# A graph layer on one core: magnitudes taken by ScalarE, z pairs between the first units, and another order for the last group's products, weight pairs and root

### What does this kernel compute?

```python
mask = (adj > 0).astype(x.dtype)
deg = jnp.sum(mask, axis=1, keepdims=True)
agg = mask @ x / jnp.maximum(deg, 1.0)
self_f = x @ W_self + b_self
nb_f = agg @ W_nb + b_nb
out = jnp.concatenate([self_f, nb_f], axis=-1) @ W_comb + b_comb
y = x + relu(out)
result = (y - mean(y)) / sqrt(var(y) + 1e-5)        # per row
```

### What was edited?

At the start, the eight magnitude reductions leave VectorE: ScalarE takes the absolute value of each chunk with an accumulated sum per row, a bound on the largest magnitude, and loads its table ahead of its first copy. GpSimd forms the first of the five sums of each unit (`pool_comb`), and ScalarE rounds the two uncombined blocks in one instruction instead of two. Only 12 of the 16 z pairs are made before the first unit; the other four follow units 1 to 4 of group 0. The transposing and the spreading matmul stand after z pairs 8 and 9 instead of 6 and 7, the fold of the neighbour weights moves up, and the loads are issued in another order. At the end, group 3 keeps units 4 to 7 for product-wise order: three products run over units 4 to 6 and then 7, the other four over all four units. Weight pair 0 follows product Q3, pair 1 stands in the middle of Q6, and pairs 2 and 3 are split into halves. The inverse root of group 3 is taken per pair of tiles with ScalarE's square root, a reciprocal and one Newton step. The last tile pair is normalised by VectorE and ScalarE, one tile each, and stored from two queues.

```diff
...
 WARM = 7
+AHEAD = 12
...
-            sp.wait_ge(stored, 16 * (2 * (G - 1) + 4))
+            sp.wait_ge(end_ready, 1)
+            sp.dma_start(out[H - 1, G - 1, :, T - 2:T - 1, :], z[:, tile0(G - 1, 3):tile0(G - 1, 3) + 1, :]).then_inc(stored, 16)
+            sp.wait_ge(stored, 16 * (2 * (G - 1) + 5))
...
+            for c in range(CHUNKS):
+                pool.wait_ge(x_landed[c], 16)
+            for u in range(U):
...
+                if u == 0:
+                    pool.wait_ge(b_product, 1)
+                else:
+                    pool.wait_ge(hi_ready, 2 * u)
+                    pool.wait_ge(lo_ready, 3 * u)
+                nc.gpsimd.tensor_tensor(comb[:, 0, :, :], x_sb[:, 0, kp, 0:P], x_sb[:, 1, kp, P:D],
+                                        ALU.add).then_inc(pool_comb, 1)
...
             def split_hi(u):
-                nc.scalar.activation(st[:, u, 0, 5, :, :], x_sb[:, 0, kp, 0:P], ACT.Copy, scale=scale[:]).then_inc(hi_ready, 1)
-                nc.scalar.activation(st[:, u, 0, 6, :, :], x_sb[:, 1, kp, P:D], ACT.Copy, scale=scale[:]).then_inc(hi_ready, 1)
-                act.wait_ge(comb_ready, 3 * (u + 1))
+                nc.scalar.activation(st[:, u, 0, 5:7, :, :], diagonal(u), ACT.Copy, scale=scale[:]).then_inc(hi_ready, 1)
+                act.wait_ge(comb_ready, 2 * (u + 1))
+                act.wait_ge(pool_comb, u + 1)
                 nc.scalar.activation(st[:, u, 0, 0:5, :, :], comb[:], ACT.Copy, scale=scale[:]).then_inc(hi_ready, 1)
...
+            def bound(c):
+
+                act.wait_ge(x_landed[c], 16)
+                if c >= 2:
+                    act.wait_ge(bound_done, c - 1)
+                nc.scalar.activation(z[:, 24 + 4 * (c % 2):28 + 4 * (c % 2), :],
+                                     x_sb[:, c % 2, T * (c // 2):T * (c // 2 + 1), :], ACT.Abs,
+                                     accum_out=rm8[:, c:c + 1]).then_inc(bound_done, 1)
...
+            def deviation(j):
+                act.wait_ge(mv_ready, 8 * (G - 1) + 2 * j + 2)
+                nc.scalar.activation(std[:, 2 * j:2 * j + 2], mv[:, 2 * j:2 * j + 2, 1], ACT.Sqrt,
+                                     bias=eps[:]).then_inc(std_ready, 1)
+
+            def normalise_last(j, i):
+                act.wait_ge(shift_ready, j + 1)
+                tile = z[:, tile0(G - 1, j) + i, :]
+                nc.scalar.activation(tile, tile, ACT.Identity, bias=shift[:, 2 * j + i:2 * j + i + 1],
+                                     scale=r[:, 3, 2 * j + i:2 * j + i + 1]).then_inc(o_ready, 1)
...
+            nc.scalar.activation(top[:], step_bias[:], ACT.Sigmoid, bias=step_bias[:]).then_inc(table_set, 1)
             act.wait_ge(ws_product, 1)
             nc.scalar.activation(ws[:], aux[:].rearrange("p (k n) -> p k n", k=KD), ACT.Copy).then_inc(ws_ready, 1)
+            bound(0)
+            bound(1)
+            act.wait_ge(wn_product, 1)
+            nc.scalar.activation(wn[:], q[Q6][:].rearrange("p (k n) -> p k n", k=KD), ACT.Copy).then_inc(wn_ready, 1)
+            for c in range(2, CHUNKS):
+                bound(c)
...
-            act.wait_ge(wn_product, 1)
-            nc.scalar.activation(wn[:], q[Q6][:].rearrange("p (k n) -> p k n", k=KD), ACT.Copy).then_inc(wn_ready, 1)
...
+            convert(3)
             split_hi(3)
-            convert(3)
...
+                else:
+
+                    act.wait_ge(eps_set, 1)
+                    nc.scalar.activation(std_first[:], eps[:], ACT.Sqrt, bias=eps[:]).then_inc(root_set, 1)
...
             for j in range(4):
-                for i in range(2):
-                    normalise(G - 1 + j // 2, tile0(G - 1, j) + i, 2 * j + i)
-                act.wait_ge(o_ready, 2 * T * (G - 1) + 2 * (j + 1))
-                act.dma_start(out[j // 2, G - 1, :, 2 * (j % 2):2 * (j % 2) + 2, :],
-                              z[:, tile0(G - 1, j):tile0(G - 1, j) + 2, :]).then_inc(stored, 16)
+                deviation(j)
+                if j > 0:
+                    for i in range(2):
+                        normalise_last(j - 1, i)
+                    act.wait_ge(o_ready, 2 * T * (G - 1) + 2 * j)
+                    act.dma_start(out[(j - 1) // 2, G - 1, :, 2 * ((j - 1) % 2):2 * ((j - 1) % 2) + 2, :],
+                                  z[:, tile0(G - 1, j - 1):tile0(G - 1, j - 1) + 2, :]).then_inc(stored, 16)
+            normalise_last(3, 1)
+            act.wait_ge(o_ready, 2 * T * (G - 1) + 7)
+            act.dma_start(out[H - 1, G - 1, :, T - 1:T, :], z[:, tile0(G - 1, 3) + 1:tile0(G - 1, 3) + 2, :]).then_inc(stored, 16)
...
-            def absmax(c):
-                dve.wait_ge(x_landed[c], 16)
-                nc.vector.tensor_reduce(rm8[:, c:c + 1], x_sb[:, c % 2, T * (c // 2):T * (c // 2 + 1), :], AX.XY,
-                                        ALU.max, apply_absolute_value=True).then_inc(absmax_done, 1)
...
+                if m >= AHEAD:
+                    dve.wait_ge(bound_done, CHUNKS)
...
             def combine(u):
-                    dve.wait_ge(hi_ready, 3 * u)
+                    dve.wait_ge(hi_ready, 2 * u)
                     dve.wait_ge(lo_ready, 3 * u)
-                nc.vector.tensor_tensor(comb[:, 0, :, :], x_sb[:, 0, kp, 0:P], x_sb[:, 1, kp, P:D],
-                                        ALU.add).then_inc(comb_ready, 1)
+                else:
+                    for c in range(CHUNKS):
+                        dve.wait_ge(x_landed[c], 16)
...
+            def post_last(g):
+                at = POSTS * g
                 dve.wait_ge(q_done, PRODUCTS * g + Q6 + 1)
...
+            def invert_std(j, tiles):
+                dve.wait_ge(std_ready, j + 1)
...
+                pair = slice(2 * j, 2 * j + 2)
+                nc.vector.reciprocal(r[:, 0, pair], std[:, pair]).then_inc(rstd_ready, 1)
+                dve.wait_ge(rstd_ready, 4 * j + 1)
+                nc.vector.scalar_tensor_tensor(out=r_sq[:, pair], in0=r[:, 0, pair], scalar=-0.5, in1=r[:, 0, pair],
+                                               op0=ALU.mult, op1=ALU.mult).then_inc(rstd_ready, 1)
+                dve.wait_ge(rstd_ready, 4 * j + 2)
+                nc.vector.scalar_tensor_tensor(out=r_err[:, pair], in0=mv[:, pair, 1], scalar=EPS, in1=r_sq[:, pair],
+                                               op0=ALU.add, op1=ALU.mult).then_inc(rstd_ready, 1)
+                dve.wait_ge(rstd_ready, 4 * j + 3)
+                nc.vector.scalar_tensor_tensor(out=r[:, 3, pair], in0=r_err[:, pair], scalar=1.5, in1=r[:, 0, pair],
+                                               op0=ALU.add, op1=ALU.mult).then_inc(rstd_ready, 1)
+                dve.wait_ge(rstd_ready, 4 * j + 4)
+                nc.vector.scalar_tensor_tensor(out=shift[:, tiles], in0=mv[:, tiles, 0], scalar=-1.0, in1=r[:, 3, tiles],
+                                               op0=ALU.mult, op1=ALU.mult).then_inc(shift_ready, 1)
+
...
-            absmax(0)
-            absmax(1)
...
             for m in range(6):
                 drain_z(m)
-                absmax(m + 2)
-            dve.wait_ge(absmax_done, CHUNKS)
+            combine(0)
+            drain_z(6)
+            dve.wait_ge(bound_done, CHUNKS)
             nc.vector.tensor_reduce(rm[:], rm8[:], AX.X, ALU.max).then_inc(rm_ready, 1)
-            drain_z(6)
-            combine(0)
+            drain_z(7)
...
-            drain_z(8)
+            drain_z(9)
...
-            drain_z(9)
+            drain_z(10)
             combine(1)
-            drain_z(10)
...
-            drain_z(12)
             combine(2)
-            drain_z(13)
             operands(1)
-            drain_z(14)
             split_lo(2)
-            drain_z(15)
             combine(3)
             for u in range(2, U):
                 operands(u)
+                if 3 <= u < 3 + 16 - AHEAD:
+                    drain_z(AHEAD + u - 3)
                 if u + 1 < U:
                     split_lo(u + 1)
                 if u + 2 < U:
...
             g = G - 1
             for j in range(4):
                 pre(g, j, tail_bank(j))
                 residual(g, j)
+                if j == 1:
+                    post_last(g)
+                if j > 0:
+                    invert_std(j - 1, slice(2 * j - 2, 2 * j))
                 row_stats(g, j)
-                if j == 1:
-                    dve.wait_ge(o_ready, 2 * T * g)
-                if j % 2:
-                    root(g + j // 2, slice(T * (j // 2), T * (j // 2 + 1)), 8 * g + 2 * (j + 1))
+            invert_std(3, slice(7, 8))
+            tile = z[:, tile0(g, 3), :]
+            nc.vector.tensor_scalar(tile, tile, mv[:, 6, 0:1], r[:, 3, 6:7], ALU.subtract, ALU.mult).then_inc(end_ready, 1)
...
+                if AHEAD > m >= 6:
                     pe.wait_ge(z_drained, m - 5)
+                if m > AHEAD:
+                    pe.wait_ge(z_drained, m)
...
+            def w_half(g, j, bank, c):
+                for i in range(2):
+                    at = (2 * (j % 2) + i) * P
```

(177 more changed lines are left out.)

### Where does the old version spend its time?

The page is one execution under the profiler, slowest core; times in us unless marked ns, Lnnn a source line. Parts: engine busy times, 40 slices in busy tenths (PEclk is TensorE's granted clock), DMA queues, the critical chain, the costliest instruction groups (busy, mean ns, idle before and its releaser), DMA issues.

```text
span 297.7 us, 3371 instructions
## 1 busy us (share of the span) xinstructions
PE 264.6 (89%) x1219; PEld 143.0 (48%) x1219; DVE 225.9 (76%) x496; ACT 169.4 (57%) x136; POOL 0.7 (0%) x6
## 2 busy tenths in 40 slices
PE   6898894999956999999999999999999999999800
PEld 3786681344422444555544455554445455545600
DVE  1498799999998496579879557899767489835792
ACT  0303984788886475575567857664696675006022
POOL 0000000000000000000000000000000000000000
PEclk9999999799995999999999999999999999999965
DMA  7999996177779949989986899996769991001111
GB/s 266 414 416 414 421 374 252 28 297 291 293 291 360 376 163 360 356 315 341 329 300 249 307 375 356 354 343 273 282 230 352 374 408 48 2 0 70 70 72 70
DMA packets 13552, 81.08 MB, mean 272 GB/s; under 512 B 1632, under 2 KB 1760, under 8 KB 5344
## 3 DMA queue, kind: packets, MB, share of 16 engines
q1 hardware_dynamic: 11808, 76.55, 67.2%
q10 hardware_dynamic: 1728, 4.33, 3.7%
HBM read 76.68 MB, written 4.19 MB: 272 GB/s over the span
## 4 chain that ended last, share of the span: by engine, by line
PE 58%; DVE 17%; ACT 12%; DMA 7%; issue 5%; ACTq 0%; SPq 0%; DVEq 0%
PE q L591 46%; ACT ring L249 8%; DMA adj_sb<-adj_t 7%; PE aux L631 7%; PE q L584 2%; ACT z L268 2%; DVE st L354 2%; DVE comb L338 2%; DVE ring L381 2%; DVE z L430 1%; DVE comb L342 1%; PE q L637 1%; DVE stats L445 1%; DVE z L438 1%; DVE z L328 1%
## 5 line engine op out<-in xcount | busy, mean ns | idle before, releaser
L591 PE MATMUL q<-ring,st 128*128 128x512 fp8e3 x896 | 200.6, 384 | 10.1 <-DVE ring L386 5.7
L249 ACT ACTIVATE ring<-adj_sb,step_bias 128x2048 uint8<-128x2048 int32 x64 | 126.2, 1997 | 67.9 <-DMA adj_sb<-adj_t 49.0
L591 PEld LDWEIGHTS q<-ring,st 128*128 128x128 f16 x896 | 87.9, 99 | 116.8 <-DVE ring L386 6.2
L370 DVE TENSOR_TENSOR acc<-acc,ring 128x1024 uint16<-128x1024 uint16 x28 | 19.3, 688 | 26.2 <-ACT ring L249 26.2
L584 PE MATMUL q<-ws,scratch 128*128 128x256 f32 x128 | 29.3, 383 | 3.3 <-ACT ws L280 2.0
L381 DVE TENSOR_TENSOR ring<-ring 128x768 int32<-128x768 int32 x32 | 30.4, 951 | 0.1
L584 PEld LDWEIGHTS q<-ws,scratch 128*128 128x128 f32 x128 | 23.9, 190 | 7.8 <-ACT ws L280 2.4
L268 ACT ACTIVATE z<-z,shift,r 128x256 f32<-128x256 f32 x32 | 16.8, 590 | 17.6 <-DVE shift L473 15.5
L386 DVE TENSOR_TENSOR ring<-ring,neg 128x512 int32<-128x512 int32 x32 | 22.2, 692 | 3.4
L631 PE MATMUL aux<-wn,scratch 128*128 128x256 f32 x96 | 22.9, 381 | 1.3 <-DVE z L430 1.3
L631 PEld LDWEIGHTS aux<-wn,scratch 128*128 128x128 f32 x96 | 18.1, 190 | 5.4 <-DVE z L430 2.1
(11 more groups left out here) (66 smaller groups left out, 116.3 us busy)
## 6 DMA issues: line engine op xcount, KB each, us to landing
adj_sb<-adj_t SPq DMA_DIRECT2D x64, 1024.0 KB, 6.9
scratch<-x_t SPq DMA_DIRECT2D x8, 512.0 KB, 8.6
x_sb<-x_rows SPq DMA_DIRECT2D x8, 512.0 KB, 10.1
out<-z ACTq DMA_DIRECT2D x6, 512.0 KB, 2.6
out<-z ACTq DMA_DIRECT2D x4, 256.0 KB, 2.0
ring<-w_self SPq DMA_DIRECT2D x1, 512.0 KB, 3.8
ring<-w_nb SPq DMA_DIRECT2D x1, 512.0 KB, 7.4
bc<-b_comb ACTq DMA_DIRECT2D x1, 128.0 KB, 5.2
```

The lines of the kernel that those rows point to most:

```text
L249: nc.scalar.activation(ring[:, v % SLOTS, k, 0:4, :], adj_sb[:, n % ADJ, :, :], ACT.Sigmoid, bias=step_bias[:], scale=STEP).then_inc(conv_ ...
L370: nc.vector.tensor_tensor(lanes, lanes, slot[:, :, 2:4, :].bitcast(U16), ALU.add).then_inc(summed, 1)
L591: last = nc.tensor.matmul(q[j][:], st[:, u, part, LEFT[j], k, :], ring[:, (U * g + u) % SLOTS, k, RIGHT[j], :].bitcast(F8), start=(u == 0 ...
```

### How long did it take before?

| what | value |
|---|---|
| median of 3 runs | 299.67 us (299.56 to 301.35) |
| the profiled execution, its own time | 299.53 us |
| span of its profile | 297.7 us |
| busy: TensorE matmul / VectorE / ScalarE / GpSimd | 264.6 / 225.9 / 169.4 / 0.7 us |
| the 896 matmuls of the units (line 591): busy | 200.6 us, so 6.27 us for the 28 of one unit |
| 62 to 88 us: TensorE / VectorE / ScalarE busy | 24.32 / 25.27 / 22.07 of 26 us |
| 88 to 104 us: TensorE busy, granted clock | 11.95 of 16 us, 0.79 |
| 104 to 264 us: TensorE busy | 158.74 of 160 us |
| 277 to 298 us: TensorE / VectorE busy | 4.63 / 14.22 of 21 us |

### Faster or slower?

The kernel now needs 1.0% less time.

The changed kernel takes 296.81 us (296.63 to 296.87) against 299.73 us before, a ratio of 0.990 (95% interval 0.986 to 0.993): 2.9 us faster, where 6.7 were forecast. The profiled span fell from 297.7 to 294.9 us. The start of group 0's last stage divides it: before, that stage started at 92.05 us with 205.65 us to go; now it starts at 93.66 us with 201.24 us to go. The end gained 4.4 us and the front lost 1.6.

What follows compares the result with a forecast made beforehand. VectorE, not TensorE, was taken to set the pace where the change acts. 299.7 less 2.9 (front) and 4.7 (end) gives 292.1 us; new waits take back about 0.9: 293.0 us predicted, range 290.3 to 296.5.

Steps and rivals of the forecast that it cites:

- the end: After TensorE's last work: VectorE ends at about 289.8 us, last store at about 293; 4.7 us gained.
- the front: Ahead of group 0's last stage: VectorE's savings move the rest of the kernel forward by 2.9 us.
- seven adds of 0.41 us: After the scale, in group 0: VectorE loses these adds to GpSimd, 2.9 us in all.
- the 0.9 set aside for new waits between engines: Whole kernel: new waits between engines take back about 0.9 us of the gains.
- The rival named: Group 0: GpSimd's add takes some 4 us, ScalarE waits every unit; about 302 us; slower by over 1%: 0.04.
- The magnitudes: At the start: 9.7 us of VectorE work removed, buying little more than the adds' gain.
- The scale: At the start, behind more z pairs: moves from 29.0 to about 31 us.
- the first rounding: After the scale: began at 31.05 us behind a conversion, so the later scale loses nothing there.
- The z pairs among the units: Group 0: four z pairs, 7.4 us, fall into TensorE's idle time.
- some 11.4 (281.6 to 293): Kernel's end: TensorE finishes near 281.6 us and the last store comes at about 293.
- let TensorE finish when it did before: At the end: TensorE has the same work and still finishes near 281.6 us.

Runs made afterwards that it cites:

- the front alone: The changed kernel's front (magnitudes on ScalarE, GpSimd's add, z pairs among the units, load order) with the kernel before's end: 300.79 us, ratio 1.003.
- the end alone: The kernel before with only the change's last-group order, weight pairs, root and last stores: 295.05 us, ratio 0.983.

### Why was the prediction half wrong?

The changed kernel is 2.9 us faster because its new end saves 4.4 us and its new front costs 1.6. The forecast had the end nearly right (4.7) and the front wrong in sign (2.9 us of gain).

**The main cause: GpSimd's add takes VectorE's time.** The forecast counted seven adds of 0.41 us that leave VectorE as 2.9 us of gain at the front. That step failed: it gave the moved add no price on VectorE. In each unit from unit 2 on, GpSimd's add and VectorE's two combining operations want to read SBUF at the same time, and they take turns: VectorE's second operation grew from 0.68 to 1.22 us. With GpSimd adding only 2 of 128 columns it fell back to 0.68 us. The step from unit to unit gives the price: 7.26 us in the kernel before, 6.92 with the two-column add, 7.45 with the whole add. So VectorE saved 0.34 us per unit and paid 0.53. The last stage of group 0 started at 89.36 us with the two-column add, against 93.66 with the whole add and 92.05 in the kernel before. With the add back on VectorE it started at 91.83 us, and the add alone in the kernel before made that kernel 0.25% slower (0.01 to 0.49%). The Trainium skill's page "SBUF — State Buffer", section "Who interferes with whom", says that a VectorE instruction with two SBUF inputs contends with a GpSimd instruction that reads SBUF. The traces agree: both inputs of the combining operations are in SBUF, while a z drain, with one input in PSUM, kept its 0.69 us beside the same add, and the add its 0.73. Reading the same x is not enough either: a reduction of x, with one input, ran beside the add without loss (1.21 and 0.72 us). One difference is not set apart by these runs: the combining operations and the add also write into the same buffer, `comb`, and the z drain and the reduction do not.

**How much of the miss that is.** The forecast had the front 2.9 us sooner, and it came 1.6 us later. From the combining of unit 2 to the last stage the changed kernel took 50.33 us, and 47.18 with the two-column add: 3.15 us are the turns. Another 1.15 us had been lost by unit 2 (43.33 against 42.18), and that is not the add's: the first weight fold took 2.71 us instead of 1.99, the load for z pair 8 was issued 0.9 us later, and the scale came at 31.80 us against 30.69. With the front alone, where the fold took 2.14 us, the last stage started at 92.61 us, 0.6 us later than before and not 1.6. So some 1 us of the miss comes from the start-up and not from the step that failed; why the fold took longer in the one execution stays open. The terms add up: 4.5 us at the front and 0.3 at the end, less the 0.9 set aside for new waits between engines, make 3.9, and the time missed the forecast by 3.8 (296.8 against 293.0).

**The rival named was the wrong one.** The forecast feared an add of 4 us for which ScalarE would wait. The add takes 0.73 us when nothing is in its way; it was VectorE, the engine that sets the pace, that waited.

**The magnitudes bought next to nothing, as forecast.** 9.7 us of reductions left VectorE, yet with the add back on VectorE and all else of the change in place the last stage started only 0.2 us sooner than before (91.83 against 92.05). The scale came 2.9 us later (31.80 against 28.87 us; 2 were forecast), since its two matmuls stand behind more z pairs. The forecast held that the first rounding would not suffer. In the profiled execution it slid from 31.05 to 32.00 us, but in three other traces with the same place of the two matmuls it came at 30.65 to 30.89 us, so that step stands. With the two matmuls after z pairs 6 and 7 again the scale came at 27.91 us, but the rounding at 31.13 and the last stage at 92.80.

**The z pairs among the units cost TensorE nothing that counts, as forecast.** It still waited 5.5 us for the last operands of group 0 (5.7 before).

**The end was right in sum, by two misses that nearly cancel.** 4.7 us were forecast; from the start of group 0's last stage to the end of the span 201.24 us are left instead of 205.65, 4.4 us less, and with the end alone 200.75. Chains of five small operations after a square root, laid between the tiles, took the place of two chains of thirteen, and the last weight pairs no longer wait in line. So the span ends 10.4 us after the last matmul instead of 16.1, where the forecast had some 11.4 (281.6 to 293). But the forecast also let TensorE finish when it did before, and the last matmul ends 2.9 us later: 1.6 come from the front and 1.3 from group 3, which reorders its units. There TensorE waits 1.9 us instead of 1.3 and is busy 0.6 us longer.

### What carries over to other kernels?

Work moved from VectorE to GpSimd can still cost VectorE time. Before counting such a gain, look at what VectorE does in that moment: beside combining operations with two SBUF inputs the moved add cost VectorE 0.53 us per unit here, more than the 0.34 us that it saved; beside a z drain it cost nothing. Divide the profile of a change with two halves at the point where one engine becomes busy without a gap, and price each half by itself: here one half was worth the whole gain and the other was worth less than nothing.

### What did the runs show of the hardware that was not expected?

- The turns are whole instructions, not a slower pace: a GpSimd add of 4 elements per partition that started 0.04 us behind a VectorE operation with two SBUF inputs took 0.71 us, as long as what it sat behind, while the VectorE operation kept its 0.69 us. Beside a z drain an add of the same size took 0.20 us.
- Who starts first decides. Where the add had run for 0.38 us when VectorE's operation began, it took 0.72 us and VectorE lost 0.21; where VectorE began first, its next operation took 0.54 us longer.
- The same front started its last stage at 92.61 us in one execution and at 93.66 in another. The later one was 0.77 us behind by the issue of one load of 512 KB (18.80 against 18.03 us), after a weight fold of 2.71 us against 2.14, and that load took another 0.6 us longer to land.
